# Adding the bias b2 of a gated graph layer: ScalarE writes it into PSUM ahead of the matmuls

### What is the reference?

```
ei   = concatenate([x[src], edge_attr_64])            # 20625 x 320
core = maximum(ei @ W1 + b1, 0) @ W2 + b2             # 20625 x 256
gate = sigmoid(ei @ Wg + bg)
agg  = segment_sum(gate * core, dst, 625)
x    = layernorm(layernorm(agg + x) * gamma + beta + x)
```

### Which lines change?

The matrix of b2 parts, its preparation on VectorE, ScalarE and GpSimd and the matmuls of ones are taken out. b2 is loaded twice side by side over all 128 partitions (`b2b`). For each block and bank ScalarE copies `b2b` into the PSUM bank after VectorE has read the previous block's contents, and the remaining six matmuls of each tile accumulate onto that. Ahead of the layer, TensorE opens each of the two banks once with a matmul whose result is overwritten.

```
-        b2pad_raw = sb("b2pad_raw", [P, D])
-        b2hi = sb("b2hi", [P, D], F32R)
-        b2r = sb("b2r", [P, D], F32R)
+        b2b = sb("b2b", [P, 2, D])
...
-            sp.wait_ge(pool_const, 2)
-            for row in (0, 32):
-                sp.dma_start(b2pad_raw[row:row + 1, :], b2).then_inc(s_b2, 16)
+            for n in range(2):
+                sp.dma_start(b2b[:, n, :], b2.partition_broadcast(P)).then_inc(s_b2, 16)
...
-            nc.gpsimd.memset(b2pad_raw[:, :], 0.0).then_inc(pool_const, 1)
...
-            act.wait_ge(s_b2, 32)
-            nc.scalar.activation(b2hi[:, :], b2pad_raw[:, :], ACT.Copy).then_inc(hi_w, 1)
...
+            def seed(b, c):
+
+                if at_least(b, 1):
+                    act.wait_ge(L[1]["m_done"], 2 * (b - 1) + c + 1)
+                elif c == 0:
+                    act.wait_ge(opened, 1)
+                    act.wait_ge(s_b2, 32)
+                nc.scalar.activation(bank[4 + c][:, :].rearrange("p (t d) -> p t d", t=2), b2b[:, :, :], ACT.Copy).then_inc(L[1]["seeded"], 1)
+
             def step1(b, half, q):
+                if not at_least(b, 1):
+                    seed(b, 0)
+                    seed(b, 1)
...
                     part0(1, b - 1, 1 - q, 0)
+                    if inside(b):
+                        seed(b, 0)
                     if pairs_of(b - 1) == 2:
                         part0(1, b - 1, 1 - q, 1)
+                    if inside(b) and pairs_of(b) == 2:
+                        seed(b, 1)
                     part1(1, b - 1, 1 - q, 0)
...
-                if t % 2 == 0 and at_least(b, 1):
-                    pe.wait_ge(L[1]["m_done"], 2 * (b - 1) + c + 1)
-                passes = [(ones_r[:, :], b2r[:, :])]
-                passes += [(v[:, q, k, t * P:(t + 1) * P], w2[w][:, k, :]) for k in range(KD) for v, w in ((hh, 0), (hh, 1), (hl, 0))]
+                if t % 2 == 0:
+                    pe.wait_ge(L[1]["seeded"], 2 * b + c + 1)
+                passes = [(v[:, q, k, t * P:(t + 1) * P], w2[w][:, k, :]) for k in range(KD) for v, w in ((hh, 0), (hh, 1), (hl, 0))]
                 for n, (lhs, rhs) in enumerate(passes):
-                    mm = nc.tensor.matmul(bank[4 + c][:, (t % 2) * D:(t % 2 + 1) * D], lhs, rhs, start=(n == 0), stop=(n == len(passes) - 1))
+                    mm = nc.tensor.matmul(bank[4 + c][:, (t % 2) * D:(t % 2 + 1) * D], lhs, rhs, start=False, stop=(n == len(passes) - 1),
+                                          skip_group_check=True)
...
+            for c in range(2):
+                mm = nc.tensor.matmul(bank[4 + c][:, :], ones_r[:, :], wp[:, :], start=True, stop=True)
+            mm.then_inc(opened, 1)
...
-            nc.vector.memset(b2r[:, :].bitcast(F32), 0.0).then_inc(b2z, 1)
-            dve.wait_ge(b2z, 1)
-            nc.vector.tensor_copy(b2r[0:32, :], b2hi[0:32, :].bitcast(F32))
-            nc.vector.tensor_tensor(b2r[32:64, :], b2pad_raw[32:64, :], b2hi[32:64, :].bitcast(F32), ALU.subtract).then_inc(lo_w, 1)
```

More of the change, by code:

```diff
@@ L199, in gnn_two_layers @@
                "slot_done", "oh_done", "acc_done", "u_mm", "rh_done", "rl_done",
-               "gate_in", "gate_done", "mp2_pool", "summed", "all_summed")} for k in range(2)]
+               "gate_in", "gate_done", "seeded", "mp2_pool", "summed", "all_summed")} for k in range(2)]
         loaded = [two("loaded_l0_"), two("loaded_l1_")]
@@ L206, in gnn_two_layers @@
         lnstep, xbn2_done, x1b_done, shift_done = sem("lnstep"), sem("xbn2_done"), sem("x1b_done"), sem("shift_done")
-        b2z = sem("b2z")
+        opened = sem("opened")
         xt_mm, xt_done, p_mm, p_done, fin_mm = (sem(n) for n in (
@@ L334, in _ @@
                            allow_small_or_imprecise_dtypes=True).then_inc(pool_const, 1)
-            nc.gpsimd.memset(b2pad_raw[:, :], 0.0).then_inc(pool_const, 1)
             nc.gpsimd.memset(ident[:, :], 0.0).then_inc(pool_const, 1)
-            pool.wait_ge(pool_const, 3)
+            pool.wait_ge(pool_const, 2)
             nc.gpsimd.affine_select(out=ident[:, :], in_=ident[:, :], compare_op=ALU.not_equal, fill=1.0, base=0,
@@ L755, in layer1 @@
                 run_steps(pe, step, NBLK + 1)
-            pe.wait_ge(hi_w, 6)
-            pe.wait_ge(lo_w, 6)
+            pe.wait_ge(hi_w, 5)
+            pe.wait_ge(lo_w, 5)
+            for c in range(2):
+                mm = nc.tensor.matmul(bank[4 + c][:, :], ones_r[:, :], wp[:, :], start=True, stop=True)
+            mm.then_inc(opened, 1)
             keep_warm(WARM_EDGE)
@@ L954, in _ @@
                 nc.vector.tensor_tensor(xn[:, t, :], xn[:, t, :], bn2b[:, :], ALU.add).then_inc(xbn2_done, 1)
-            dve.wait_ge(hi_w, 6)
+            dve.wait_ge(hi_w, 5)
             nc.vector.tensor_tensor(w2[1][:, :, :], w2_raw[:, :, :], w2[0][:, :, :].bitcast(F32), ALU.subtract).then_inc(lo_w, 1)
```

### What does the profiler show before the change?

The page is one execution under the profiler, slowest core; times in us unless marked ns, Lnnn a source line. Parts: engine busy times, 40 slices in busy tenths (PEclk is TensorE's granted clock), DMA queues, the critical chain, the costliest instruction groups (busy, mean ns, idle before and its releaser), DMA issues.

```text
span 891.5 us, 20870 instructions
## 1 busy us (share of the span) xinstructions
PE 837.0 (94%) x7118; PEld 766.8 (86%) x7118; DVE 644.1 (72%) x1082; ACT 543.0 (61%) x894; POOL 578.7 (65%) x625
## 2 busy tenths in 40 slices
PE   6999999999999999999999989799999999999991
PEld 5899999999999999999999977688989999898980
DVE  5577776776666677666676643498888888888884
ACT  4477766666666666666667421466666666666661
POOL 3666666676666676666676103788888888888820
PEclk9999999999999999999999999799999999999997
DMA  5933333333223333223322003656656666666601
GB/s 154 268 109 95 95 94 94 94 88 88 74 79 94 94 89 87 75 79 94 94 81 67 20 3 96 186 158 175 186 167 183 185 184 177 173 176 172 178 26 31
DMA packets 45706, 103.93 MB, mean 117 GB/s; under 512 B 7981, under 2 KB 13593, under 8 KB 45674
## 3 DMA queue, kind: packets, MB, share of 16 engines
q0 software_dynamic: 20864, 63.89, 25.2%
q1 hardware_dynamic: 24378, 39.62, 15.0%
q10 hardware_dynamic: 432, 0.00, 0.0%
HBM read 100.93 MB, written 2.56 MB: 116 GB/s over the span
## 4 chain that ended last, share of the span: by engine, by line
PE 61%; POOL 17%; issue 10%; DMA 6%; DVE 3%; ACT 1%; POOLq 0%; SPq 0%; ACTq 0%; DVEq 0%
PE bank L583 26%; PE bank L567 25%; POOL xg L306 11%; DMA xg<-ptab,src_slot 5%; PE bank L551 4%; POOL xl L322 3%; POOL mp L351 1%; DMA be2b<-in_be 1%; PE bank L602 1%; PE bank L736 1%; PE bank L639 1%; PE bank L668 1%; POOL turn L304 1%; DMA ptab<-mf_gate 1%; POOL src_slot L294 1%
## 5 line engine op out<-in xcount | busy, mean ns | idle before, releaser
L322 POOL TENSOR_TENSOR xl<-raw,xh 128x1024 fp32r<-128x1024 f32 (+2 forms) x81 | 146.7, 1811 | 129.7 <-ACT xh L390 129.6
L425 ACT ACTIVATE mp<-mf_gate 128x512 bf16<-128x512 f32 x162 | 102.1, 631 | 198.4 <-DVE mf_gate L880 115.8
L306 POOL DMA_INDIRECT xg<-xtab,src_slot x162 | 184.3, 1138 | 43.4 <-issue 43.2
L306 POOL DMA_INDIRECT xg<-ptab,src_slot x162 | 163.3, 1008 | 44.1 <-issue 44.1
L583 PE MATMUL bank<-we_l,hh 128*128 128x256 f32 x648 | 183.4, 283 | 0.0
L583 PE MATMUL bank<-we_h,hh 128*128 128x256 f32 x648 | 183.2, 283 | 0.0
L583 PE MATMUL bank<-we_h,hl 128*128 128x256 f32 x648 | 183.2, 283 | 0.0
L873 DVE TENSOR_TENSOR hl<-hf,hh 128x512 fp32r<-128x512 f32 (+1 forms) x164 | 115.2, 703 | 73.2 <-ACT hf L415 73.2
L900 DVE TENSOR_TENSOR mp<-mf_gate,mp 128x512 bf16<-128x512 f32 (+1 forms) x162 | 151.6, 936 | 4.2 <-ACT mp L432 3.1
L567 PE MATMUL bank<-xh,we_h 128*128 128x512 f32 (+1 forms) x328 | 132.3, 403 | 8.0 <-issue 5.4
L412 ACT ACTIVATE hh<-bank,be1c 128x512 fp32r<-128x512 f32 (+1 forms) x164 | 112.4, 685 | 31.4 <-PE bank L567 31.4
(11 more groups left out here) (120 smaller groups left out, 1664.6 us busy)
## 6 DMA issues: line engine op xcount, KB each, us to landing
raw<-in_efT SPq DMA_DIRECT2D x40, 512.0 KB, 4.0
raw<-in_eaT SPq DMA_DIRECT2D x80, 128.0 KB, 2.9
xg<-xtab,src_slot POOLq DMA_INDIRECT x162, 3.0
xg<-ptab,src_slot POOLq DMA_INDIRECT x162
ptab<-mf_gate SPq DMA_DIRECT2D x5, 250.0 KB
wn<-in_Wn SPq DMA_DIRECT2D x2, 512.0 KB
xn<-in_x SPq DMA_DIRECT2D x1, 625.0 KB
xtab<-yn SPq DMA_DIRECT2D x1, 625.0 KB
```

The lines of the kernel that those rows point to most:

```text
L306: nc.gpsimd.indirect_dma_start(xg[:, q, t, 0:width], None, table, bass.IndirectOffsetOnAxis(ap=src_slot[:, q, t:t + 1].bitcast(U32), axis= ...
L322: nc.gpsimd.tensor_tensor(xl[:, q, 0:n, 0:e], raw[:, q, 0:n, 0:e], xh[:, q, 0:n, 0:e].bitcast(F32), ALU.subtract).then_inc(L[k]["lo_done"], 1)
L425: nc.scalar.activation(mp[0][:, q, tiles, :], mf[:, q, tiles, :], ACT.Relu if k == 0 else ACT.Copy).then_inc(L[k]["mp0_done"], 1)
```

### How fast was the old version?

| | |
|---|---|
| median of three runs | 888.09 us |
| span of the profiled execution | 891.5 us |
| its mean granted TensorE clock | 0.979 |
| TensorE matmuls busy, whole span | 837.0 us (94%) |
| VectorE busy | 644.1 us (72%) |
| GpSimd busy | 578.7 us (65%) |
| ScalarE busy | 543.0 us (61%) |
| TensorE busy, 600 to 850 us (in the gated layer) | 238.38 of 250 us, granted clock 1.00 |
| VectorE, GpSimd, ScalarE busy there | 217.50, 212.84, 164.71 us |

### What was predicted before the run?

The prediction took GpSimd to bound the gated layer, so steady blocks gain 0 and only fill and drain gain: 888.1 - 0.6 = 887.5 us, 8 times in 10 between 885.5 and 889.8.

### What happened to the run time?

Change in run time: +1.6%.

The changed kernel takes 906.06 us, median of 4 runs (904.58 to 906.46), against 888.82 us (888.04 to 893.0) for the kernel before beside it: ratio 1.0159, 95% interval 1.0129 to 1.0189. It is slower by about 1.6%, some 14 us by that ratio; the two medians stand 17.2 us apart. The profiled span grew from 891.5 to 904.0 us, by 12.5 us, at nearly the same mean granted clock (0.979 and 0.981).

The account below looks back on a forecast made before the run.

Parts of the forecast that it names:

- GpSimd and not TensorE sets the pace of this layer: Gated layer, 600 to 850 us: GpSimd's gathers, issue gaps, subtraction and bf16 piece fill 240.8 of 250 us, without waiting.
- TensorE's saved 20 us: Gated layer: four matmuls fewer per block save TensorE 0.5 us, about 20 us over 162 tiles, becoming longer waits for gathers.
- ScalarE has room for its copies: Gated layer: two copies a block, about 0.63 us each, fit because ScalarE idles 70.2 us in 250 us.
- the sum there is 0: The 38 or so steady blocks of the gated layer: TensorE's saving only lengthens its waits, so the time changes by 0.
- half microseconds hoped for in the fill and the drain: Start and end of the gated layer: 0.5 us gained at each, part given back to ScalarE's new copies, 0.6 us net.
- The way to a slower end that was named: Steady blocks: one gather in each of 38 stretches from 1.006 to 1.23 us, adding 8.5 us; slower by over 0.2%: 0.13.

### Why was the prediction wrong?

The prediction said 887.5 us, no change beyond 0.2%; it came out 1.6% slower.

The main cause of the measured outcome: without its ones matmuls TensorE hands VectorE the products of a block earlier, VectorE's operations that read two tensors from SBUF (the one-hot matrix for the sums by destination, and those that split a product into bf16 pieces) then fall on GpSimd's one-element operation `turn` ahead of a block's gathers and on the gathers, and these are held up. GpSimd sets the pace of the gated layer. A step free of it took 7.12 us in the kernel before, one with it 7.71 in the changed kernel; since some of the steps before were long already, the mean of 40 steps grew from 7.37 to 7.67 us, together from 294.9 to 306.8, 11.9 of the 12.5 us of span. Three more kernels show the cause. The second column is their time against the kernel before beside them, the third what the 162 gathers and 41 `turn` operations took together, the fourth the time from the first `turn` to the last.

| kernel | ratio | gathers and `turn`, us | 40 steps, us |
|---|---|---|---|
| before | 1 | 172.2 | 294.9 |
| changed, VectorE's second product of a block made to wait for GpSimd's subtraction | 1.0001 (0.9967 to 1.0035) | 174.0 | 296.1 |
| changed, a matmul of ones with zeros in the place of the old one | 0.9984 (0.9954 to 1.0015) | 175.5 | 297.5 |
| changed | 1.0159 (1.0129 to 1.0189) | 186.3 | 306.8 |
| before, the matmul of ones left out and no copies added | 1.0148 (1.0081 to 1.0215) | 187.0 | 307.0 |

- That GpSimd and not TensorE sets the pace of this layer was right; after the change GpSimd still waits for no other engine.
- That TensorE's saved 20 us turn into waits for gathers was right in kind: between 600 and 850 us these waits rose from 10.5 to 33.5 us.
- That ScalarE has room for its copies was right: they took 0.58 us each, and the kernel with the copies and the old length of TensorE's block was no slower than the kernel before.
- That the saved time changes nothing in the steady blocks ("the sum there is 0") is the step that failed. It took the durations of GpSimd's operations as fixed. They depend on what VectorE does when they begin: in a long step the one-element operation went from 0.18 to 0.37 us, the first gather from 0.99 to 1.27, the second from 0.95 to 1.06. Measured in place of 0: 11.9 us over 40 steps.
- Of the half microseconds hoped for in the fill and the drain, the fill's came in size: the first `turn` began 0.3 us earlier, and from it to the sixth passed 35.4 instead of 36.0 us, though single steps in that stretch differ by up to 0.7 us either way. The drain's did not: from the last `turn` to the end it took 1.0 us longer.
- The way to a slower end that was named, gathers that stretch to 1.23 us as the work of TensorE and VectorE shifts against GpSimd's, is what happened. It was priced at 8.5 us, by one gather of a step, and held unlikely (0.13 for any slowing beyond 0.2%). In a long step the first gather, its neighbour and the one-element operation are all hit, by 0.58 us together. That the kernel before was close to this could be read from its trace: 7 of its 41 steps had the long one-element operation, and the mean of a gather, 1006 ns, was above the 0.95 to 0.99 us of its short steps.

Why the change makes nearly all steps long, and not some: VectorE's one-hot moved 0.97 us ahead against GpSimd's subtraction (1.78 to 0.81 us behind its start), although four matmuls, 0.12 us apart in the trace, are only 0.48 us. In the changed kernel's last two steps with a short `turn` (at 580 and 587 us) it stood 1.29 and 1.38 us behind, in the next three 1.00, 0.66 and 0.81: so the rest came with the long steps. Why is argued and not tested by itself: TensorE starts a block when its gathers have landed, so when GpSimd's step is 0.59 us longer, TensorE's end stands that much earlier against the next step, and the meeting sustains itself. The kernel before left this state again each time, as its 7 long `turn` operations come in runs of at most three; the changed one does not.

### What carries over to other kernels?

Time taken from an engine that does not set the pace need not be free: here it moved the work of its neighbour against the engine that does. Where VectorE and GpSimd both run all the time, look in the timeline at what VectorE does when each GpSimd operation begins, and compare a GpSimd operation's shortest with its mean duration; here a gap between them (0.95 to 0.99 against 1.006 us) was contention, and it moved with the order. A wait that keeps VectorE behind GpSimd can then be worth more than the work saved: here it took back the 1.6%, though it gained nothing over the kernel before.

### What did the runs show of the hardware?

In these traces a gather or the one-element operation `turn` of GpSimd is held up when it begins during a VectorE operation that reads two tensors from SBUF, and by how much comes out alike wherever it was worked out, in the changed kernel and in the one with VectorE held back: the time to the end of VectorE's operation, less about 0.13 us. In a step of the changed kernel `turn` began 0.32 us ahead of the one-hot's end and took 0.19 us more; the first gather began 0.41 us ahead of the end of the operation that takes a bf16 piece off the product, and took 0.28 more; the second began 0.23 us ahead of the end of the operation that makes the third piece, and took 0.11 more. With VectorE held back, a gather began 0.26 us ahead of such an end and took 0.12 more, another 0.37 us ahead and took 0.25 more. It holds over the gated layer of all five traces, taken against the shortest times (0.18 us for `turn`, 0.99 for the first gather of a step, 0.95 for the others). For 413 of the 1015 gathers and `turn` operations this gives a delay of more than 0.03 us; 401 show it to within 0.04 us, and the other 12, which began within 0.03 us of VectorE's own start, were not delayed. Of the remaining 602, 596 lie within 0.04 us of the shortest time. VectorE operations of 0.69 us whose one operand is a PSUM bank did not do it: `turn` at 706.83 us lay inside one in the kernel before and took 0.18 us. In the other direction, the one-hot begun 0.45 us ahead of the end of GpSimd's subtraction took 0.74 instead of 0.42 us, 0.32 more, which is the same size.

The Trainium skill, page "SBUF — State Buffer", section "SBUF: two separate sides", says that VectorE and GpSimd share a pair of SBUF ports as an exclusive lock, which a VectorE operation with two SBUF inputs also takes, against a GpSimd operation that reads SBUF, and that whoever comes second is fully blocked. By that rule the later operation ends with or behind the earlier one, and the traces agree: 703.61 us for `turn` behind 703.56 for the one-hot. The same sentence has the lock held for the whole instruction. If the gathers, which take their indices from SBUF, are counted among such GpSimd operations, the measurement differs for them and decides: a one-hot begun 0.20 us after the start of a 0.99 us gather (707.36 and 707.16 us in the kernel before) took its 0.42 us, and the gather was not lengthened.
